# Graph attention in two layers: the row maxima turned by VectorE and carried through DRAM, with the score stream five steps ahead

### Which function is being tuned?

```python
qkv = layer_norm(x, g1, be1) @ w_qkv                      # q, k, v: 4096 x 8 x 16
scores = jnp.einsum('nhd,mhd->hnm', q, k) * SCALE
scores = jnp.where((adj != 0)[None, :, :], scores, -jnp.inf)
attn = jax.nn.softmax(scores, axis=-1)
x = x + jnp.einsum('hnm,mhd->nhd', attn, v).reshape(n, DIM) @ w_proj + b_proj
x = x + jax.nn.gelu(layer_norm(x, g2, be2) @ w1 + b1) @ w2 + b2
```

### What does the change do?

TensorE no longer turns the maxima. They now go to a small tile of 32 columns (head, upper or lower half, quarter of the queries); VectorE transposes it in square blocks of 32, four DMAs store the blocks to a DRAM tensor, and four load it back as rows of 512 under the rows of q. ScalarE's copy of q_t, the identity in float32r and the zeroed staging tile are gone. The A stream is 20 scores, five steps, ahead of the B stream.

```diff
-LEAD = 16
+LEAD = 20
 ...
+            def store_maxima(L, p):
+                gp = L * PASSES + p
+                sp.wait_ge(turned, gp + 1)
+                if gp >= 2:
+                    sp.wait_ge(q_ready, (gp - 1) * 64)
+                for b in range(P // 32):
+                    sp.dma_start(max_dram[gp % 2, :, 32 * b:32 * b + 32], stage_t[32 * b:32 * b + 32, gp % 2, :]
+                                 ).then_inc(max_stored, 16)
+
+            def load_maxima(L, p):
+                gp = L * PASSES + p
+                sp.wait_ge(max_stored, (gp + 1) * 64)
+                rows = max_dram[gp % 2].rearrange("(i a t) c -> i a (t c)", i=4, a=2)
+                for i in range(4):
+                    r0 = 64 * (i % 2) + KROWS
+                    sp.dma_start(q_t[r0:r0 + 2, (L * NB + p // 2) % Q_SLOTS, p % 2 * 2 + i // 2, :].bitcast(F32),
+                                 rows[i]).then_inc(q_ready, 16)
 ...
+                for p in range(PASSES):
+                    order.append((p * MT - 3.6, "y", p))      # store_maxima
+                    order.append((p * MT - 2.3, "x", p))      # load_maxima
 ...
-                else:
-                    p = n // 2
-                    pe.wait_ge(neg_ready, L * PASSES + p + 1)
-                    pe.matmul(bank, idr[:], q_t[:, (L * NB + p // 2) % Q_SLOTS, p % 2 * 2 + n % 2, :],
-                              start=True, stop=False)
-                    for t in range(NS):
-                        mm = pe.matmul(bank[:, t * P:(t + 1) * P], stage[:, t * 2 + n % 2, :], idr[:],
-                                       start=False, stop=t == NS - 1)
-                    mm.then_inc(turned, 1)
 ...
                 if s == 0:
-                    pe.wait_ge(q_ready, L * 2 * PASSES + 2 * (t // MT) + 2)
+                    pe.wait_ge(q_ready, (L * PASSES + t // MT + 1) * 64)
 ...
-            def keep_q(L, n):
-                act.wait_ge(turned, L * 2 * PASSES + n + 1)
-                j = JOBS.index(("turn", n))
-                nc.scalar.activation(q_t[:, (L * NB + n // 4) % Q_SLOTS, n % 4, :], ps_a[:, j % A_BANKS, :],
-                                     ACT.Copy).then_inc(q_ready, 1)
 ...
+            def turn(L, p):
+                gp = L * PASSES + p
+                dve.wait_ge(neg_ready, gp + 1)
+                if gp >= 2:
+                    dve.wait_ge(max_stored, (gp - 1) * 64)
+                dve.transpose(stage_t[:, gp % 2, :], stage[:].rearrange("p i t -> p (i t)")).then_inc(turned, 1)
 ...
                         if n % UNITS == 3:
                             rest_of_neg(L, n // UNITS - 1)
+                        if n % UNITS == 4:
+                            turn(L, n // UNITS - 1)
```

More of the change, by code:

```diff
@@ L56 @@
 STEPS = PASSES * MT
-JOBS, SCORE_JOB, TURNS, STEP_JOBS = [], [], [], []
 def scores_before(t):
     return min(FIRST + 4 * t, NSC)
[L64 to L75, removed]
 def step_of_score(n):
@@ L101, in gnn_kernel @@
         mt_dram = nc.dram_tensor("mt_dram", (NB * MT, P, TILE), BF16, kind="Internal").ap()
+        max_dram = nc.dram_tensor("max_dram", (2, 4 * 2 * NS, TILE // NS), F32, kind="Internal").ap()
         o_dram = nc.dram_tensor("attn_dram", (NB, P, 2, TILE), F32, kind="Internal").ap()
@@ L118, in gnn_kernel @@
         pmax = sb("pmax", [P, 2, NS * 4, NC], F32)
-        halves = sb("halves", [P, NS * 4, 2], F32)
-        idr = sb("idr", [P, P], F32R)
-        stage = sb("stage", [P, NS * 2, P], F32R)
+        halves = sb("halves", [P, 4 * NS, 2], F32)
+        stage = sb("stage", [P, 4 * 2, NS], F32)
+        stage_t = sb("stage_t", [P, 2, 4 * 2 * NS], F32)
         o_sb = sb("o_sb", [P, 2, TILE], F32)
@@ L177, in gnn_kernel @@
         max_ready, hi_ready, hi_kept, neg_ready = sem("max_ready"), sem("hi_ready"), sem("hi_kept"), sem("neg_ready")
-        turned, q_ready = sem("turned"), sem("q_ready")
+        turned, max_stored, q_ready = sem("turned"), sem("max_stored"), sem("q_ready")
         half_added = sem("half_added")
@@ L363, in _ @@
                         load_q(L, i)
+                    if kind == "y":
+                        store_maxima(L, i)
+                    if kind == "x":
+                        load_maxima(L, i)
                     if kind == "o":
@@ L424, in project, with score_a @@
                     project_group(gi, gx)
[L426 to L432, removed]
-                    else:
[L434 to L443, removed]
-                    p = n // 2
-                    pe.wait_ge(neg_ready, L * PASSES + p + 1)
-                    pe.matmul(bank, idr[:], q_t[:, (L * NB + p // 2) % Q_SLOTS, p % 2 * 2 + n % 2, :],
-                              start=True, stop=False)
-                    for t in range(NS):
-                        mm = pe.matmul(bank[:, t * P:(t + 1) * P], stage[:, t * 2 + n % 2, :], idr[:],
-                                       start=False, stop=t == NS - 1)
-                    mm.then_inc(turned, 1)
+            def score_a(L, n):
+                p, q, mb, i = n // UNITS, n // (4 * NC) % NS, n // 4 % NC, n % 4
+                gb, pair, r0 = L * NB + p // 2, p % 2 * 2 + i // 2, 64 * (i % 2)
+                if p % 2 == 0 and n % UNITS == 0:
+                    pe.wait_ge(q_loaded[gb % Q_SLOTS], (gb // Q_SLOTS + 1) * 16)
+                if L * NSC + n >= A_BANKS:
+                    pe.wait_ge(a_done, L * NSC + n - A_BANKS + 1)
+                pe.matmul(ps_a[:, (L * NSC + n) % A_BANKS, :], q_t[r0:r0 + KROWS, gb % Q_SLOTS, pair, q * P:(q + 1) * P],
+                          k_t[r0:r0 + KROWS, pair, mb * TILE:(mb + 1) * TILE], start=True, stop=True).then_inc(a_scored, 1)
             def gather_v(L, t):
@@ L483, in b_step @@
                 nb, quad, s = t // (2 * MT), t // MT % 2, t % MT
-                jobs = STEP_JOBS[t]
+                jobs = range(scores_before(t), scores_before(t + 1))
                 for j in jobs[:2]:
-                    a_job(L, j)
+                    score_a(L, j)
                 if L == 0:
@@ L532, in attend @@
             def attend(L):
-                for j in range(FIRST_JOBS):
-                    a_job(L, j)
+                for n in range(FIRST):
+                    score_a(L, n)
                 for t in range(STEPS):
@@ L703, in attend @@
                     made += 1
-                keep_q(L, 0)
-                keep_q(L, 1)
                 for t in range(STEPS):
@@ L710, in attend @@
                     exp_pair(L, t, 1)
-                    if t in TURNS:
-                        keep_q(L, TURNS.index(t))
                     while made < len(visits) and visit_step(visits[made]) - 3 < t + 1:
@@ L755, in _ @@
             dve.wait_ge(loaded, 48)
-            dve.tensor_copy(idr[:], idf[:])
             dve.memset(minus_half[:], -0.5)
-            dve.memset(stage[:].bitcast(F32), 0.0)
             dve.memset(far[:], FAR)
@@ L811, in take_max @@
                 p, q, mb, i = n // UNITS, n // (4 * NC) % NS, n // 4 % NC, n % 4
-                v, bank = n // 4, SCORE_JOB[n] % A_BANKS
+                v, bank = n // 4, (L * NSC + n) % A_BANKS
                 if i == 0:
@@ L820, in take_max, with by_head @@
                                          1.0, LOWEST, ALU.subtract, ALU.max,
[L821 to L829, removed]
+                                         pmax[:, p % 2, i * NS + q, mb:mb + 1]).then_inc(a_done, 1)
+            rows = stage[:].rearrange("p (i a) (t c) -> p i a t c", i=4, c=1)
+            hi, lo = rows[:, :, 0, :, :], rows[:, :, 1, :, :]
+            def by_head(a):
+                return a.rearrange("p (i t) c -> p i t c", i=4)
             def reduce_max(L, p):
@@ L835, in round_neg @@
             def round_neg(L, p):
-                dve.wait_ge(turned, (L * PASSES + p) * 2)
-                dve.tensor_reduce(hi, by_rows(pmax[:, p % 2]), AXIS.X, ALU.max, negate=True).then_inc(hi_ready, 1)
+                dve.wait_ge(turned, L * PASSES + p)
+                dve.tensor_reduce(hi.bitcast(F32R), by_head(pmax[:, p % 2]), AXIS.X, ALU.max, negate=True).then_inc(hi_ready, 1)
             def keep_hi(L, p):
                 dve.wait_ge(hi_ready, L * PASSES + p + 1)
-                dve.tensor_reduce(by_rows(halves[:, :, 1:2]), hi.bitcast(F32), AXIS.X, ALU.max).then_inc(hi_kept, 1)
+                dve.tensor_reduce(by_head(halves[:, :, 1:2]), rows[:, :, 0, :, :], AXIS.X, ALU.max).then_inc(hi_kept, 1)
             def rest_of_neg(L, p):
@@ L846, in rest_of_neg @@
                 with nc.allow_low_precision(reason="what the upper half leaves of a float32 fits the lower one"):
-                    dve.tensor_reduce(lo, by_rows(halves[:]), AXIS.X, ALU.add, negate=True).then_inc(neg_ready, 1)
+                    dve.tensor_reduce(lo.bitcast(F32R), by_head(halves[:]), AXIS.X, ALU.add, negate=True).then_inc(neg_ready, 1)
+            def turn(L, p):
[4 more added lines that the diff above has]
+                dve.transpose(stage_t[:, gp % 2, :], stage[:].rearrange("p i t -> p (i t)")).then_inc(turned, 1)
```

(1 more changed line is left out.)

### Where does the old version spend its time?

One profiled execution on the slowest core, in us unless ns is written; L12 is line 12 of the kernel. 1 busy time (PEld: TensorE's weight loads), 2 busy tenths in 40 slices (PEclk: granted clock), 3 DMA queues, 4 the chain that ended last, 5 costly groups with the idle time before them and its releaser, 6 DMA issues.

```text
span 3596.8 us, 68634 instructions
## 1 busy us (share of the span) xinstructions
PE 3453.3 (96%) x22636; PEld 1453.4 (40%) x22636; DVE 2844.5 (79%) x8934; ACT 2368.3 (66%) x2660; POOL 2487.4 (69%) x1476
## 2 busy tenths in 40 slices
PE   5899999999999999999869999999999999999988
PEld 3443333343434343432634443334344343444326
DVE  6888888888888888880458888888888888888604
ACT  4448787877778787867342466666666666666753
POOL 1058878787878787888010488888888888888870
PEclk9689999999999999999886799999999999999989
DMA  3568787878787869773232545555555555555532
GB/s 129 177 218 267 233 276 233 277 230 281 225 285 221 288 217 294 220 256 96 88 103 91 163 148 179 160 174 165 172 166 169 169 166 172 163 175 161 149 94 68
DMA packets 480351, 676.32 MB, mean 188 GB/s; under 512 B 51552, under 2 KB 272864, under 8 KB 475616
## 3 DMA queue, kind: packets, MB, share of 16 engines
q1 hardware_dynamic: 479568, 671.83, 60.0%
q10 hardware_dynamic: 432, 0.10, 0.0%
HBM read 508.14 MB, written 165.68 MB: 187 GB/s over the span
## 4 chain that ended last, share of the span: by engine, by line
PE 46%; POOL 36%; issue 11%; DVE 3%; DMA 1%; POOLq 1%; ACT 1%; DVEq 0%; ACTq 0%; SPq 0%
POOL arena L957 36%; PE PS L441 15%; PE PS L464 13%; PE PS L477 7%; PE PS L471 6%; PE PS L409 3%; DVE spill L819 2%; POOLq L935 1%; PE PS L446 0%; DVE arena L779 0%; PE PS L587 0%; PE PS L449 0%; DMA sgn<-in_signs 0%; PE PS L400 0%; ACT arena L647 0%
## 5 line engine op out<-in xcount | busy, mean ns | idle before, releaser
L819 DVE CUSTOM_DVE_ANT_0 spill<-PS,mask_n 128x512 bf16<-128x512 f32 x4096 | 2592.2, 688 | 369.1 <-PE PS L441 361.7
L957 POOL TENSOR_TENSOR arena<-arena,mask 128x1024 int32<-128x1024 int32 x896 | 2134.4, 2382 | 582.4 <-ACT arena L672 577.8
L672 ACT ACTIVATE arena<-PS 128x1024 f32<-128x1024 f32 x2048 | 1987.6, 1022 | 796.4 <-PE PS L477 761.9
L441 PE MATMUL PS<-k_t,q_t 48*128 48x512 f32 x4096 | 1405.2, 537 | 16.8 <-DMA q_t<-q_dram 12.3
L464 PE MATMUL PS<-arena,v_sb 128*32 128x512 f32 x8192 | 1092.6, 605 | 4.1 <-POOL arena L957 4.1
L441 PEld LDWEIGHTS PS<-k_t,q_t 48*128 48x128 f32 x4096 | 616.6, 194 | 1050.7 <-DVE pmax L819 963.0
L471 PE MATMUL PS<-q_t,k_t 50*128 50x512 f32 x4096 | 902.9, 477 | 0.1
L477 PE MATMUL PS<-arena,idb 64*128 64x512 bf16 x4312 | 833.6, 389 | 0.0
L471 PEld LDWEIGHTS PS<-q_t,k_t 50*128 50x128 f32 x4096 | 393.7, 187 | 89.1 <-issue 59.1
L477 PEld LDWEIGHTS PS<-arena,idb 64*128 64x128 bf16 x4312 | 206.8, 95 | 479.2 <-issue 318.9
L819 DVE DVE_READ_ACCUMULATOR2_ANT pmax<- 128x1 f32 x4096 | 342.6, 84 | 0.0
(11 more groups left out here) (57 smaller groups left out, 1011.8 us busy)
## 6 DMA issues: line engine op xcount, KB each, us to landing
mask<-m_dram SPq DMA_DIRECT2D x768, 256.0 KB, 2.7
mask_n<-mn_dram SPq DMA_DIRECT2D x768, 128.0 KB, 2.7
adj_in<-in_adj SPq DMA_DIRECT2D x256, 256.0 KB, 4.2
mask<-in_adj_t SPq DMA_DIRECT2D x256, 256.0 KB, 3.9
m_dram<-mask SPq DMA_DIRECT2D x256, 256.0 KB, 3.7
mn_dram<-mask_n SPq DMA_DIRECT2D x256, 128.0 KB, 4.2
mt_dram<-arena SPq DMA_DIRECT2D x256, 128.0 KB, 3.5
arena<-mt_dram SPq DMA_DIRECT2D x256, 128.0 KB, 2.8
```

What stands on the lines that cost most here:

```text
L441: pe.matmul(bank, q_t[r0:r0 + KROWS, gb % Q_SLOTS, pair, q * P:(q + 1) * P], k_t[r0:r0 + KROWS, pair, mb * TILE:(mb + 1) * TILE], start=Tr ...
L672: nc.scalar.activation(p_buf[:, t % P_SLOTS, 2 * half:2 * half + 2, :], ps_b[:, 2 * half:2 * half + 2, :], ACT.Exp, scale=SCALE).then_inc( ...
L819: dve.tensor_tensor_reduce(spill[:, bank, :], ps_a[:, bank, :], mask_n[:, v % N_SLOTS, :], 1.0, LOWEST, ALU.subtract, ALU.max, pmax[:, p % ...
L957: pool.tensor_tensor(p, p, m, ALU.mult).then_inc(p_masked, 1)
```

### How fast was the old version?

| | |
|---|---|
| time, median of 3 | 3600.1 us (3596.81 to 3603.47) |
| the profiled execution: time, span | 3598.59 us, 3596.8 us |
| granted TensorE clock, mean | 0.961 |
| TensorE busy | 3453.3 us (96%) |
| VectorE busy | 2844.5 us (79%) |
| GpSimd busy | 2487.4 us (69%) |
| ScalarE busy | 2368.3 us (66%) |
| 4096 maxima of VectorE, L819 | 2592.2 us busy, 688 ns each |
| 896 mask products of GpSimd, L957 | 2134.4 us busy, 2382 ns each |
| 64 copies of q_t by ScalarE, L695 | 38.5 us busy, 601 ns each |
| chain that ended last, by engine | PE 46%, POOL 36%, issue 11%, DVE 3% |

### What was predicted before the run?

The second sweep's step was taken to set the pace. Turns -60, those ahead of the first steps -5, lead +5, VectorE +8, DMAs +3 sum to -49 us: 3551 us, 8 times in 10 between 3533 and 3577.

### Did it help?

Run time went down by 1.3%.

The kernel after takes 3554.2 us (median of 4, 3549.87 to 3555.6) against 3599.5 us before (median of 4): the ratio is 0.9871, with a 95% interval of 0.9854 to 0.9888. It is faster, by 45 us or 1.3%.

What follows compares the result with a forecast made beforehand.

Steps and rivals of the forecast that it cites:

- The main term: Second sweep's running steps: taking both turns of each pass off TensorE saves 60 x 1.0 = 60 us.
- the bank held until ScalarE has copied it: Turning steps: the matmuls hold one of three score banks until ScalarE, behind its exponentials, has copied it; 3.83 against 2.82 us.
- The lead: Each layer's prologue: four more scores of about 0.7 us, less the last step losing its scores, together about 5 us added.
- the turns and copies that stand ahead of the first steps: Ahead of the first steps: removing four turns and the copies behind them gives about 5 us more off.
- The transpose: VectorE, with little slack: one transpose a pass behind four reductions, with passed-on delay 0.25 us a pass, 8 us in all.
- The trip through DRAM: Eight DMAs a pass: 8.2 us, or 9.7 with the store at 4.2; layer 0 may lose a little, 3 us allowed.
- The time to spare: From the transpose's end to the next pass's first step needing the rows: 10.3 us.
- its way to a slower kernel: SyncE's busy queue reaches the store late, all 32 passes stall over 2 us, mask loads slip: about 3620 us; slower 0.06.

### Why was the prediction right, and which of its steps were not?

**The main term held.** The prediction took 1.0 us for each of 60 turning steps, 60 us in all, because TensorE's five float32r matmuls stand in its order and a turning step was 3.83 us long, a plain one 2.82 us. Both traces show it: in layer 1, where TensorE hardly waits for the rows, 14 passes of 32 steps shrink from 1298.0 to 1270.4 us, 2.0 us a pass for two turns. This is the main cause of the measured 45 us. Two kernels show which part of a turn costs it. With the turns kept and ScalarE's 64 copies and all waits for them left out, the kernel took 3600.0 us, against 3598.9 us for the kernel before (ratio 1.0002, 0.9993 to 1.0012). With the copies kept and only the first of the five matmuls left, it took 3573.2 us, 26 us less, and a turning step 0.4 us less. The prediction named, beside the matmuls, the bank held until ScalarE has copied it; that part of its reason is wrong, as neither the copy nor the wait for it costs anything. How the remaining 0.6 us of a turn divides between its first matmul (0.50 us in the record) and the wait for a free bank ahead of it (0.43 us idle of the weight loads there) stays open.

**The lead.** The prediction put four more scores in each layer's prologue at 5 us, and took 5 us off for the turns and copies that stand ahead of the first steps. Both sizes were off, in ways that cancel. The kernel after with four steps of lead, as before, has prologues 7.5 us shorter in sum than the kernel before (4.33 and 3.14 us): that is what the turns were worth there, where the granted clock is 0.50. Five steps instead of four put back 3.4 us of it. Together the prologues come out 4.1 us shorter (2.6 and 1.5 us) instead of unchanged. The kernel before with only the lead raised from four to five steps took 3605.1 us, 6 us more (ratio 1.0017, 1.0007 to 1.0026), so the lead does not gain time; it buys the time in which DRAM is written and read.

**The transpose was put too high.** 8 us were allowed for VectorE: 0.25 us a pass. It takes 0.21 us a pass, and no step is longer for it: the step beside the reductions is 2.99 to 3.02 us in most passes of layer 1, with the transpose and, in the kernel before with the same lead, without it. It costs nothing that the traces show.

**The trip through DRAM was put too low.** This is the step that failed. The prediction had 10.3 us from the transpose to the first use of the rows, read in layer 1, counted 8.2 to 9.7 us of issues and landings, and charged 3 us. The time to spare was right: 10.15 us in most passes of layer 1 in the kernel after, 10.6 us at the same places of layer 0 when nothing waits. The trip was not. At the seven places of layer 0 where TensorE waits, from 11.2 to 12.7 us pass between transpose and use. One of them beside a pass of layer 1, in us:

| part of the trip | layer 1 | layer 0 |
|---|---|---|
| end of the transpose to the first store's issue | 0.03 | 2.97 |
| the four stores' issues | 1.71 | 1.77 |
| to the first load's issue | 1.94 | 3.04 |
| to the start of the last load's issue | 0.92 | 0.93 |
| until its rows are there | 2.21 | 3.81 |
| sum | 6.81 | 12.52 |

The prediction had nothing for the first line, and in the third only the landing of the stores. In layer 0 SyncE has four other issues ahead of the first store, the last of them waiting for ScalarE's mask rows, and six more between the last store and the first load. These two lines make 4.0 us of the 5.7 us by which the trip is longer there, the later landing of the loads 1.6 us. At the seven places the first store goes out 2.2 to 3.3 us behind the transpose, and the last load lands 2.3 to 3.8 us after its issue starts (1.5 to 2.5 us in layer 1). So what the prediction described as its way to a slower kernel, SyncE reaching the store late, did come, but in 7 passes of 32.

What it cost was shown by three kernels. With the loads sent to a spare tile and TensorE's wait dropped, all eight DMAs still issued, the kernel took 3541.7 us, 12.5 us less than the kernel after, and the first 13 passes of layer 0 were 16.0 us shorter in the trace. With six steps of lead instead of five it took 3542.6 us, and the same passes were as short as without the wait. With four steps it took 3586.5 us, and the waits grew from 9.0 to 33.6 us. So the term was 12 to 16 us, not 3.

TensorE's wait by name, 9.0 us in 7 places, tells only part of it. Behind the three longest waits (1.6, 1.9 and 1.9 us) the granted clock is 0.50, 1.2 instead of 2.4 GHz, from 303.7 to 306.9, from 491.5 to 494.7 and from 1051.2 to 1057.9 us. The eight matmuls that gather the values of a step then take 1.94 us instead of 1.06. Set against the kernel with the loads sent to a spare tile, whose clock stays at 1.00 there, these three places cost 11.7 us for 5.4 us of wait. Behind the four shorter waits (0.5 to 1.3 us) the clock stays at 1.00, and they cost 4.4 us for 3.6 us of wait. So some 6 of the 7 us beyond the wait are the slower clock. The prediction had no term for it.

The Trainium skill, "DMA: Bandwidth & Descriptors", section "Anatomy of one DMA", says that DMA engines do not wait on semaphores, and that any wait is done by the issuing sequencer before it dispatches. The traces agree: the store's 3 us of delay lies ahead of its issue, behind SyncE's other issues and waits. The same page's "Latency and other measured facts" gives HBM 0.2 us of latency on average and 2 us at high load, and calls it the dominant part of a DMA's fixed cost of about 2 us. That fits what is seen here, without proving it: the last load of 4 KB took 2.3 to 3.8 us at the seven places of layer 0, where the core moves 216 to 297 GB/s in the slices of the page, and 1.5 to 2.5 us in layer 1, where it moves about 170 GB/s.

**Why the sum was nearly exact.** The forecast was -49 us (3551 us), the result -45 us (3554.2 us, inside the range). With the loads sent to a spare tile and no wait for them, the steps of both layers are 57.5 us shorter than before; forecast were 60 less 8 for the transpose, 52. Layer 0's wait took back 16.0 instead of 3. The prologues gave 4.1 instead of 0. The sum, -57.5 + 16.0 - 4.1 = -45.6 us, is within 1 us of the difference of the two spans, -44.7. Errors of 5.5 and 4 us in one direction and of 13 us in the other made a total that looks better than its parts: that it came within 4 us was luck.

### What carries over to other kernels?

When an operation stands in the order of the engine that paces the steps, its price is read as the difference between a step with it and one without, and it is worth moving even to a path several times as long, if that path has a lead. Size that lead by the busiest stretch, counting the issuing queue's order (what stands ahead of the issue, and what that waits for) and not only the transfers: here 11.2 to 12.7 us in layer 0 against 10.3 us to spare, read in layer 1. One more step of lead, for 5 us of prologue, bought back 16 us of passes, 11.6 us in all. The cost of a wait is more than the idle time that carries its name: three waits of under 2 us were each followed by a stretch at half the clock. Compare whole stretches, and look at the granted clock in them.

### What did the runs show of the hardware beyond what was expected?

- A load of 4 KB from DRAM took up to 3.81 us from the start of its issue until its rows were there, in layer 0, where the page shows the DMA engines busy for 7 or 8 tenths of most slices. The issues of a pass took 1.77 us for the four stores and 1.18 us for the four loads of SyncE's time, 2.95 us together, as long as a step.
- Three pauses of TensorE of 1.6 to 1.9 us in an otherwise busy stretch were each followed by a granted clock of 0.50 over 3 to 7 us; four of 0.5 to 1.3 us were not. The three places cost 11.7 us for 5.4 us of wait, the four 4.4 us for 3.6 us.
- A VectorE transpose of 128 x 32 float32 took 0.21 us.
- Four float32r matmuls of 128 x 128 that stand at 0.56 us in the records were worth 0.4 us of a step when taken out.
